# Attention on one core: masks and first tiles loaded ahead, more sums on GpSimd, values taken in pairs of steps

### What is the reference?

```python
x = L0_attn_x                                            # (1, 2048, 512)
x = x + layernorm(attn(layernorm(x)))                    # H = 16, D = 32
x = x + layernorm(ffn(layernorm(x)))                     # 32 experts, top 4, and a shared expert

def attn(x):
    q, k, v = x @ w_q.T, x @ w_k.T, x @ w_v.T            # split into heads
    q, k = rope(q), rope(k)
    scores = where(block_mask, q @ k.T * D ** -0.5, -inf)
    return (softmax(scores) @ v) @ w_o.T
```

### Which lines change?

- The gap between projection and attention: the mask rows are copied in one DRAM to DRAM transfer during projection (the mask's constant becomes a power of two, -2^90), and the first query and key chunk with their mask rows are loaded during projection into tiles that both stages share. Stacks become one tile for each chunk, each waited for by itself; mask rows come chunk by chunk.
- Weights and tables: the weight of v has its own raw buffer and is loaded and split early; the rotary tables come in two chunk buffers; the normalised x is written in place.
- Sums: GpSimd takes three of four full steps in place of every second one, so that 84 of 160 steps have no `den` matmuls in place of 48, with 72 GpSimd additions in place of 36; six probability tiles in place of four; the wait for `den` moves to the first step that uses it.
- Order: values of two steps follow the scores of the next two, in place of one and one.

```diff
-BIG = -1.0e30
+BIG = -2.0 ** 90
...
+def load_heads(eng, to, heads_dram, s, g, c, ready):
+    for r, part in enumerate(((0, 0, 1), (0, 1, 0))[s]):
+        eng.dma_start(to[r * D:(r + 1) * D].bitcast(F32),
+                      heads_dram["qk"[s]][part, g * P:(g + 1) * P, c * QC:(c + 1) * QC]
+                      .rearrange("(e j) t -> e j t", j=HG)).then_inc(ready, 16)
+def load_rows(eng, to, rows_dram, s, c, ready):
+    at, n = ((0, Q_ROWS), (Q_ROWS, K_ROWS))[s]
+    eng.dma_start(to[MASK_ROW:MASK_ROW + n].bitcast(F32),
+                  rows_dram[at:at + n, c * QC:(c + 1) * QC].rearrange("r (o t) -> r o t", o=1)
+                  .to_broadcast([n, HG, QC])).then_inc(ready, 16)
... (project)
-        w_raw = [m.sb(f"a_w_raw{b}", [P, KC, C]) for b in range(2)]
+        w_raw = [m.sb(f"a_w_raw_{n}", [P, KC, C]) for n in "qkv"]
-        cos, sin = m.sb("a_cos", [P, T]), m.sb("a_sin", [P, T])
+        cos, sin = m.sb("a_cos", [P, 2, QC]), m.sb("a_sin", [P, 2, QC])
...
+            def load_first():
+                for r in (0, NG % RING):
+                    sp.wait_ge(heads_out[r], 32 * len(range(r, NG + 1, RING)))
+                sp.wait_ge(rows_out, 16)
+                load_heads(sp, first_q, heads_dram, 0, 0, 0, first_in)
+                load_heads(sp, first_k, heads_dram, 1, 0, 0, first_in)
+                load_rows(sp, first_q, rows_dram, 0, 0, first_in)
+                load_rows(sp, first_k, rows_dram, 1, 0, first_in)
...
             load_w(1)
+            load_w(2)
+            load_tables(1)
...
+            sp.dma_start(rows_dram, score_rows).then_inc(rows_out, 16)
...
-                if slot == NG:
-                    load_w(2)
-            for q in range(NQ):
-                if q:
-                    sp.wait_ge(rows_out, 16 * q)
-                sp.dma_start(rows[:], score_rows[:, q * QC:(q + 1) * QC]).then_inc(rows_in, 16)
-                sp.wait_ge(rows_copied, q + 1)
-                sp.dma_start(rows_dram[:, q * QC:(q + 1) * QC], rows_r[:].bitcast(F32)).then_inc(rows_out, 16)
-            sp.wait_ge(rows_out, 16 * NQ)
+                if slot == N // 2:
+                    load_first()
+            sp.wait_ge(first_in, 16 * 8)
...
-            for q in range(NQ):
-                act.wait_ge(rows_in, 16 * (q + 1))
-                if q:
-                    act.wait_ge(rows_out, 16 * q)
-                act.copy(rows_r[:], rows[:]).then_inc(rows_copied, 1)
... (attention_order)
-        if s:
-            order.append(("values", s - 1))
-            if steps[s - 1][0] != b:
-                order.append(("normalise", steps[s - 1][0]))
-    order.append(("values", len(steps) - 1))
+        if i % 2 and s > 1:
+            for was in (s - 3, s - 2):
+                order.append(("values", was))
+            if i == 1:
+                order.append(("normalise", b - 1))
+    for was in (len(steps) - 2, len(steps) - 1):
+        order.append(("values", was))
... (attention)
-    RING, PROBS, AFTER_ADDS = 6, 4, 4
-    added = [[i for i in range(1, steps_in[b] - AFTER_ADDS, 2)] if qc else [] for b, (g, qc) in enumerate(blocks)]
+    RING, PROBS = 6, 6
+    added = [[i for i in range(steps_in[b] - QT + 1) if i % QT != QT - 1] if qc else []
+             for b, (g, qc) in enumerate(blocks)]
+    first_den = [min(set(range(n)) - set(a)) for n, a in zip(steps_in, added)]
...
-        kst = [m.sb(f"k_stack{b}", [P, HG, T], F32R) for b in range(2)]
-        qst = m.sb("q_stack", [P, HG, T], F32R)
-        probs = m.sb("probs", [P, PROBS, HG, QC])
+        kst = [[m.sb(f"k_stack{b}_{c}", [P, HG, QC], F32R) if b or c else first_k for c in range(NQ)]
+               for b in range(2)]
+        qst = [m.sb(f"q_stack{c}", [P, HG, QC], F32R) if c else first_q for c in range(NQ)]
+        probs = [m.sb(f"probs{n}", [P, HG, QC]) for n in range(PROBS)]
...
-            load_stack(sp, 0, 0, 0)
-            load_rows(sp, qst, Q_ROWS, first, 0, q_rows_in)
-            load_rows(sp, qst, Q_ROWS, rest, 0, q_rows_in)
             for c in range(1, NQ):
                 load_stack(sp, 0, 0, c)
-            load_rows(sp, kst[1], K_ROWS, slice(0, T), Q_ROWS, k_rows_in[1])
+                load_rows(sp, qst[c], rows_dram, 0, c, q_in[c])
+            for c in range(NQ):
+                load_rows(sp, kst[1][c], rows_dram, 1, c, k_in[1][c])
...
                 if i == 0 and b:
                     pe.wait_ge(pv_copied, b)
-                    pe.wait_ge(den_read, b)
...
                 if i not in added[b]:
+                    if i == first_den[b] and b:
+                        pe.wait_ge(den_read, b)
...
-            load_stack(act, 1, 0, 0)
-            load_rows(act, kst[0], K_ROWS, slice(0, T), Q_ROWS, k_rows_in[0])
             for c in range(1, NQ):
                 load_stack(act, 1, 0, c)
+                load_rows(act, kst[0][c], rows_dram, 1, c, k_in[0][c])
```

More of the change, by code:

```diff
@@ L116, in staggered @@
                 step(at - lag)
+MASK_ROW = 3 * D
+MAX_ROW = MASK_ROW + NT
+M_ROWS, S_ROWS = MAX_ROW, MAX_ROW + 2
+def load_heads(eng, to, heads_dram, s, g, c, ready):
[8 more added lines that the diff above has]
+                  .to_broadcast([n, HG, QC])).then_inc(ready, 16)
 def project(nc, signals, x_dram, identity_dram, weights, cos_dram, sin_dram, score_rows, heads_dram, rows_dram,
-            ident, neg_half, v):
+            ident, neg_half, v, first_q, first_k):
     NB = QT
@@ L129, in project @@
         m = Mem(nc, ctx)
-        w_raw = [m.sb(f"a_w_raw{b}", [P, KC, C]) for b in range(2)]
+        w_raw = [m.sb(f"a_w_raw_{n}", [P, KC, C]) for n in "qkv"]
         w = [m.sb(f"a_w{n}", [P, 2, KC, C], F32R) for n in "qkv"]
-        cos, sin = m.sb("a_cos", [P, T]), m.sb("a_sin", [P, T])
-        xt, xn = m.sb("a_x", [P, NB, C]), m.sb("a_xn", [P, NB, C])
+        cos, sin = m.sb("a_cos", [P, 2, QC]), m.sb("a_sin", [P, 2, QC])
+        xt = m.sb("a_x", [P, NB, C])
         xh = [m.sb(f"a_xh{b}", [P, 2, KC, QC], F32R) for b in range(2)]
@@ L139, in project @@
         veps, rstd = m.sb("a_var_eps", [P, NB]), m.sb("a_rstd", [P, NB])
-        rows = m.sb("a_rows", [Q_ROWS + K_ROWS, QC])
-        rows_r = m.sb("a_rows_r", [Q_ROWS + K_ROWS, QC], F32R)
         tp, qk, vb = m.ps("a_tp", [P, 2, KC, P]), m.ps("a_qk", [P, BANKS, QC]), m.ps("a_v", [P, 2, C])
-        ident_in, tables_in, consts_set = signals.sem("a_ident_in"), signals.sem("a_tables_in"), signals.sem("a_consts_set")
+        ident_in, consts_set = signals.sem("a_ident_in"), signals.sem("a_consts_set")
+        tables_in = [signals.sem(f"a_tables_in{b}") for b in range(2)]
         w_in = [signals.sem(f"a_w_in{n}") for n in "qkv"]
@@ L156, in project @@
         v_projected, v_copied, chunk_used = signals.sem("a_v_projected"), signals.sem("a_v_copied"), signals.sem("a_chunk_used")
-        rows_in, rows_copied, rows_out = signals.sem("a_rows_in"), signals.sem("a_rows_copied"), signals.sem("a_rows_out")
+        rows_out, first_in = signals.sem("a_rows_out"), signals.sem("a_first_in")
         block = ctx.enter_context(nc.Block())
@@ L171, in load_x @@
                 if n >= NB:
-                    sp.wait_ge(xn_done, n - NB + 1)
+                    sp.wait_ge(turned, n - NB + 1)
                 sp.dma_start(xt[:, n % NB], x_dram[n * P:(n + 1) * P, :]).then_inc(x_in[n % NB], 16)
             def load_w(n):
-                if n == 2:
-                    sp.wait_ge(w_split, NG)
-                sp.dma_start(w_raw[n % 2][:], weights[n].rearrange("(k p) n -> p k n", p=P)).then_inc(w_in[n], 16)
+                sp.dma_start(w_raw[n][:], weights[n].rearrange("(k p) n -> p k n", p=P)).then_inc(w_in[n], 16)
             def swap_halves(slot):
@@ L193, in store_heads, with load_tables @@
                                  hilo[:, slot % RING, part].bitcast(F32)).then_inc(heads_out[slot % RING], 16)
+            def load_tables(c):
+                if c >= 2:
+                    sp.wait_ge(cos_done, NU * (c - 1))
+                    sp.wait_ge(sin_done, NU * (c - 1))
+                for table, dram in ((cos, cos_dram), (sin, sin_dram)):
+                    sp.dma_start(table[:, c % 2], dram[:, c * QC:(c + 1) * QC]).then_inc(tables_in[c % 2], 16)
+            def load_first():
+                for r in (0, NG % RING):
+                    sp.wait_ge(heads_out[r], 32 * len(range(r, NG + 1, RING)))
+                sp.wait_ge(rows_out, 16)
+                cols = slice(0, QC)
+                load_heads(sp, first_q, heads_dram, 0, 0, 0, first_in)
+                load_heads(sp, first_k, heads_dram, 1, 0, 0, first_in)
+                load_rows(sp, first_q, rows_dram, 0, 0, first_in)
+                load_rows(sp, first_k, rows_dram, 1, 0, first_in)
             sp.dma_start(ident[:], identity_dram).then_inc(ident_in, 16)
@@ L198, in _ @@
             load_w(0)
-            for table, dram in ((cos, cos_dram), (sin, sin_dram)):
-                sp.dma_start(table[:, 0:QC], dram[:, 0:QC]).then_inc(tables_in, 16)
+            load_tables(0)
             load_w(1)
```

(114 more changed lines are left out.)

### Where does the old version spend its time?

The page is one execution under the profiler, slowest core; times in us unless marked ns, Lnnn a source line. Parts: engine busy times, 40 slices in busy tenths (PEclk is TensorE's granted clock), DMA queues, the critical chain, the costliest instruction groups (busy, mean ns, idle before and its releaser), DMA issues. The chain is left out here.

```text
span 1953.1 us, 27713 instructions
## 1 busy us (share of the span) xinstructions
PE 1621.5 (83%) x9297; PEld 1178.9 (60%) x9298; DVE 1132.5 (58%) x2044; ACT 787.3 (40%) x1553; POOL 735.1 (38%) x584
## 2 busy tenths in 40 slices
PE   6895279979988999978849999999799999999500
PEld 4674144434544444424538888888699999999500
DVE  6674278657675667407764555554645545555266
ACT  3332034545544555643422122221366666666211
POOL 2332002321330240344423221111467767677475
PEclk9998589989998999988759999999999999999855
DMA  6554750132103101024111101120467677776265
GB/s 209 180 176 155 142 108 22 29 77 50 29 23 88 40 5 28 12 78 130 64 57 39 32 16 32 16 61 12 159 215 237 225 249 235 238 241 220 92 199 172
DMA packets 129867, 214.31 MB, mean 110 GB/s; under 512 B 14050, under 2 KB 66530, under 8 KB 129650
## 3 DMA queue, kind: packets, MB, share of 16 engines
q1 hardware_dynamic: 96689, 134.80, 22.8%
q10 hardware_dynamic: 20817, 44.97, 8.3%
q0 software_dynamic: 12288, 33.60, 5.4%
HBM read 157.93 MB, written 46.74 MB: 105 GB/s over the span
## 5 line engine op out<-in xcount | busy, mean ns | idle before, releaser
L753 DVE TENSOR_REDUCE tops<-ring 128x1 f32<-128x512 f32 (+3 forms) x640 | 347.7, 604 | 185.7 <-PE ring L650 183.5
L720 ACT ACTIVATE probs<-ring 128x512 f32<-128x512 f32 (+3 forms) x640 | 302.3, 537 | 342.5 <-PE ring L666 318.5
L650 PE MATMUL ring<-k_stack,q_stack 112*128 112x512 f32 (+3 forms) x640 | 234.0, 397 | 70.0 <-DMA k_stack<-rows_scratch 55.4
L666 PE MATMUL ring<-q_stack,k_stack 114*128 114x512 f32 (+3 forms) x640 | 245.9, 399 | 34.4 <-ACT probs L720 17.2
L666 PEld LDWEIGHTS ring<-q_stack,k_stack 114*128 114x128 f32 x640 | 120.8, 192 | 179.2 <-ACT probs L720 57.8
L627 POOL TENSOR_TENSOR sums<-probs 128x2048 f32<-128x2048 f32 x12 | 55.0, 4579 | 416.8 <-ACT probs L720 416.8
L650 PEld LDWEIGHTS ring<-k_stack,q_stack 112*128 112x128 f32 x640 | 125.5, 201 | 101.5 <-issue 55.8
L1529 PE MATMUL e_gu<-e_xgT,e_wg 128*128 128x256 f32 (+1 forms) x1152 | 152.5, 282 | 6.0 <-POOL e_wu L1494 6.0
L678 PE MATMUL pv<-probs,v 128*32 128x512 f32 (+3 forms) x1280 | 154.7, 556 | 0.2 <-ACT probs L720 0.2
L1529 PEld LDWEIGHTS e_gu<-e_xgT,e_wg 128*128 128x128 f32 (+1 forms) x1152 | 145.0, 181 | 9.1 <-issue 6.3
L1529 PE MATMUL e_gu<-e_xgT,e_wu 128*128 128x256 f32 (+1 forms) x1152 | 150.3, 280 | 0.0
(11 more groups left out here) (175 smaller groups left out, 2655.7 us busy)
## 6 DMA issues: line engine op xcount, KB each, us to landing
e_wg_raw<-in_w_gate SPq DMA_DIRECT2D x32, 704.0 KB, 4.3
e_wu_raw<-in_w_up SPq DMA_DIRECT2D x32, 704.0 KB, 5.6
y_scratch<-e_y ACTq DMA_DIRECT2D x32, 512.0 KB, 6.3
e_wd_raw<-in_w_down SPq DMA_DIRECT2D x31, 512.0 KB, 4.8
k_stack<-k_scratch ACTq DMA_DIRECT2D x48, 256.0 KB, 11.3
q_stack<-q_scratch ACTq DMA_DIRECT2D x36, 256.0 KB, 4.5
a_rot<-a_raw SPq DMA_DIRECT2D x64, 128.0 KB, 2.5
q_scratch<-a_hilo SPq DMA_DIRECT2D x32, 256.0 KB, 2.6
```

What stands on the lines that cost most here:

```text
L650: pe.matmul(out[:, 0:w], qst[0:M_ROWS, j, qt * P:(qt + 1) * P], kst[g % 2][0:M_ROWS, j, kc * QC:kc * QC + w], start=True, stop=True).then_ ...
L666: pe.matmul(out[:, q0:QC], kst[g % 2][0:S_ROWS, j, kt * P:(kt + 1) * P], qst[0:S_ROWS, j, qc * QC + q0:(qc + 1) * QC], start=True, stop=Tr ...
L720: act.activation(probs[:, s % PROBS, j, q0:QC], ring[:, bank_of["scores", s, j], q0:QC], ACT.Exp, scale=scale).then_inc(exp_done, 1)
L753: dve.tensor_reduce(tops[:, blocks[b][0] % 2, qt, j, kc:kc + 1], ring[:, bank_of["max", n], 0:w], AX.X, ALU.max).then_inc(max_done, 1)
```

### How fast was the old version?

| what | value |
|---|---|
| median of 3 | 1958.45 us (1954.83 to 1959.62) |
| profiled execution, its span | 1954.94 us, 1953.1 us |
| granted TensorE clock, mean of the span | 0.908 |
| TensorE busy (PE) | 1621.5 us, 83% |
| VectorE busy (DVE) | 1132.5 us, 58% |
| ScalarE busy (ACT) | 787.3 us, 40% |
| GpSimd busy (POOL) | 735.1 us, 38% |

### Faster or slower?

The kernel now needs 0.53% more time.

The changed kernel takes 1967.47 us (median of 8, 1963.27 to 1971.35) against 1957.59 us of the kernel before in the same runs: ratio 1.0053, 95% interval 1.0039 to 1.0067. It is 0.5% slower, where 1869 us was forecast.

The account below looks back on a forecast made before the run. Bounds taken: a chain of transfers between projection and attention, and TensorE inside attention. Gains of 25 + 13 + 7 + 44 (attention: 32 and 20, less 8) = 89 us, 1958 to 1869 us, range 1836 to 1904.

Parts of the forecast that it names:

- About 25 us of round trips go.: Gap between projection and attention: pure round trips from the mask rows to attention's first loads go, about 25 us gained.
- 13 us more up to the first score.: Gap, from attention's first loads to its first score: 40 us in place of 53, 13 us gained.
- 7 us from the early weight of v.: Projection: TensorE waited 10 us for the weight of v, which now comes early; 7 us gained.
- 36 fewer `den` groups give 32 us.: Attention: a `den` group costs about 0.9 us of TensorE; 36 fewer give 32 us.
- Half as many changes between scores and values give some 20 us.: Attention: half as many changes between scores and values, and fewer waits for exponentials, may give some 20 us more.
- Holds of VectorE cost 8 us.: Attention: GpSimd's additions double and hold VectorE's instructions beside them; 8 us given back.
- My sign: Attention: a VectorE cast of 0.17 us elsewhere took 3.69 us beside a GpSimd addition, holding the maxima.
- The strongest way to the slower side: Attention: TensorE stalls on GpSimd, 4.57 us for each of 36 new additions; 165 us lost, about 2034 us; slower 0.03.

### Why was the prediction wrong?

The kernel got 0.5% slower, 1967.5 us against 1957.6, mainly because VectorE's short instructions in attention were held by GpSimd's additions, and TensorE stood still behind VectorE and then ran at half its clock (1.2 in place of 2.4 GHz). With all 72 additions and the pairs kept, but VectorE's copies, subtraction and multiplication replaced by forms that GpSimd did not hold in the trace, the kernel took 1910.05 us (ScalarE's 16 copies of `pv`, 9.5 us of an engine with time to spare, went with them). So 57 us hang on those holds; with the gap and the sums as changed and neither holds nor pairs it took 1894.68 us.

How the loss comes about is plain in the trace. The multiplication of the context takes 0.69 us alone. Started under an addition of 4.5 us, it took 3.42 us and ended half a microsecond after the addition. In that time no row maxima were taken, all banks of the ring were full, TensorE stood still for 3.58 us, and its 512-column matmuls took 0.63 us afterwards in place of 0.40. There were 20 such holds, of the multiplication and of the short casts and copies of the row maxima, 48.9 us over the usual time, against 3 and 10.5 us before. TensorE's idle time behind VectorE in the stage rose from 25.4 to 66.4 us, and its granted clock fell from 0.96 to 0.89.

The Trainium skill's page "SBUF — State Buffer", section "Who interferes with whom", says that a VectorE instruction with two SBUF inputs contends with a GpSimd instruction that reads SBUF, that copies and casts can, and that the loser blocks for the whole instruction, while a `tensor_reduce` never contends. This case agrees where it can show it: multiplication, cast and copy were held by up to 4.2 us, each until an addition had ended, the reductions from PSUM averaged 609 ns in the stage before and 608 after with twice the GpSimd work, and the reductions put in the place of cast, copy and subtraction took 0.18 to 0.22 us each. The subtraction, which reads two SBUF tiles right behind the copy, was not held in any run (0.18 us).

The prediction went by these steps:

- "About 25 us of round trips go." Right: attention's first loads go out at 181.8 us in place of 205.6, 24 us earlier.
- "13 us more up to the first score." Too much: from first load to first score it was 45.6 us in place of 52.9, so 7 us. The DMA of the row maxima, behind all the stack loads as before, ends that wait.
- "7 us from the early weight of v." Nothing came: the wait of 10 us for that weight went, but projection's last matmul ends at 175.2 us against 174.0. In its middle, where the eight first loads now stand in the same queue, VectorE waited up to 8.4 us for rotated halves and TensorE 6.5 us for a transpose; that the loads caused this was not tried by itself. The gap thus gave 31 us, and not 45.
- "36 fewer `den` groups give 32 us." In busy time yes: TensorE's `den` matmuls fell from 113.7 to 75.4 us. In time less came. With single steps and no holds the stage was 28 us shorter than before (600.2 to 572.3 us), and the 10.5 us of holds of the kernel before had gone with them; in pairs, the new sums without holds took 20 us less than the sums of before with 11.1 us of holds (1910.05 against 1929.66 us). Part of what is missing is a new wait of 7.7 us at the last block's end, shown below.
- "Half as many changes between scores and values give some 20 us." Wrong in sign. Without any holds the pairs cost 15 us (1910.05 us in pairs, 1894.68 in single steps). The fewer changes saved TensorE no busy time in the stage, 524.8 us in pairs and 523.1 in single steps, and it waits longer for VectorE, 25.1 us against 15.7: 32 waits for the maxima's reductions in place of 18, and 8.1 us in place of 1.9 ahead of the maxima's transpose. That 16 score and maximum matmuls in a row are more than six banks can take fits this, but the number of banks was not varied.
- "Holds of VectorE cost 8 us." This step failed by most. The holds of the changed kernel cost 57 us. The kernel before had 10.5 us of holds too; at the same price they cost it some 12 us (an estimate: 57 times 10.5 over 48.9), so about 45 us were added. My sign had been one cast of 3.69 us beside an addition. Two things were left out. First, the change moves GpSimd's start. Before, its first addition of a block took the second and the fourth step, and it began 5 to 12 us after VectorE had multiplied the context of the block before. Now it takes the first two steps. In single steps it then begins only 0.06 to 2.0 us after that multiplication, and in pairs 1.7 to 3.4 us ahead of it, because the exponentials that it needs are ready by the block's end. So the context multiplication, never held before, was held in 12 of 16 blocks. With the pairs alone undone the kernel took 1917.74 us and the holds fell to 17.6 us; with the sums of before in pairs, their 36 additions and their choice of steps, it took 1929.66 us and they fell to 11.1 us; with GpSimd's start alone moved behind the multiplication it took 1937.00 us and they fell to 22.5 us. In none of the three was a multiplication held. Second, a hold costs more than its length: with GpSimd's start moved, 26.4 us of holds fewer gave 30.5 us of time.

The measured steps add up. With the gap and the sums as changed, but neither holds nor pairs, the kernel took 63 us less than before. The pairs took 15 us of that back and the holds 57, which leaves about the 10 us by which it got slower. Against the forecast, 14 of the 99 us that are missing lie in the gap, 35 in the pairs (20 forecast as gain, 15 lost) and, by the estimate above, 37 in the holds (45 in place of 8); the other 13 are what is left over, and fall to the `den` matmuls. The wait at the end of the last block is in them: GpSimd adds there without a break, and the last `den` matmul waits 7.7 us for it, in all five kernels with 72 additions and in neither with 36. These are two views of the changed kernel's timeline:

```profile
835.89 37.67 POOL L649 TENSOR_TENSOR sums<-sums,probs 128x2048 f32<-128x2048 f32 x8
...
873.62 1.94 PE L708 MATMUL den<-sums,ones_d 128*32 128x512 f32 x8 [7.74 <-POOL sums L649]
```

The strongest way to the slower side was named as TensorE waiting for GpSimd. It came through VectorE instead: TensorE's own waits for GpSimd are that one, 7.7 us.

### What carries over to other kernels?

Before work is moved to GpSimd, list the VectorE instructions beside it that read two SBUF tiles or copy SBUF to SBUF, and ask which event starts each side: where both wait for the same event they meet again and again, and each meeting can hold VectorE for nearly the GpSimd instruction's length (here a copy of 0.18 us took 4.38 us under an addition of 4.6). Which pieces of work are handed over also sets when GpSimd starts. Here an operand in PSUM, or a reduction in place of a cast, took the holds away and gave back 57 us, and moving GpSimd's start by one wait gave back 30. An order that only regroups work on TensorE also moves the moments at which the other engines start, so it has to be priced by what it makes collide.

### What was not expected of the hardware?

A small instruction is held no less than a large one: a copy of 128x16 elements that takes 0.18 us took 4.38 us under an addition, the multiplication of 128x512 elements 3.48 us at most. And a stall of TensorE of 3 to 4 us costs beyond itself: behind the one shown above the granted clock fell from 2.4 to 1.2 GHz, and 512-column matmuls took 0.63 us in place of 0.40. The stage's time at 1.2 GHz was 136 us with 48.9 us of holds and 60 us with none.
